# Turning the attention probabilities with VectorE blocks and transfers instead of TensorE transposes

**Profiler page.** The page is one execution under the profiler, slowest core; times in us unless marked ns, Lnnn a source line. Parts: engine busy times, 40 slices in busy tenths (PEclk is TensorE's granted clock), DMA queues, the critical chain, the costliest instruction groups (busy, mean ns, idle before and its releaser), DMA issues.

```text
span 2697.5 us, 61313 instructions
## 1 busy us (share of the span) xinstructions
PE 2570.3 (95%) x20258; PEld 2137.7 (79%) x20258; DVE 2101.4 (78%) x4083; ACT 1782.9 (66%) x6186; POOL 891.0 (33%) x527
## 2 busy tenths in 40 slices
PE   7899999999999999999999999999999999977665
PEld 6788888888888888888888888888888888865554
DVE  5977878777787787877877778777787787875887
ACT  4666666666666666666666666666666666665988
POOL 2133333223233233322323333323232233122877
PEclk9999999999999999999999999999999999988888
DMA  5545545445454454444545445445454454587997
GB/s 218 191 163 184 179 165 191 165 174 188 163 192 166 180 186 168 180 172 167 196 163 183 169 179 194 164 174 181 165 189 166 181 191 155 195 317 309 413 420 286
DMA packets 154767, 538.26 MB, mean 200 GB/s; under 512 B 17554, under 2 KB 50322, under 8 KB 107666
## 3 DMA queue, kind: packets, MB, share of 16 engines
q1 hardware_dynamic: 154514, 534.87, 53.3%
HBM read 425.75 MB, written 109.05 MB: 198 GB/s over the span
## 4 chain that ended last, share of the span: by engine, by line
PE 88%; DVE 3%; ACT 3%; ACTq 2%; issue 2%; POOL 0%; DMA 0%; SPq 0%; DVEq 0%; POOLq 0%
PE bank L541 79%; PE bank L592 8%; ACT bnT L1523 2%; ACTq L1507 2%; ACTq L1523 1%; PE bank L1419 1%; DVE prob L1049 1%; PE bank L1458 0%; DVE prob L1032 0%; DVE x_in L1588 0%; DVE table_area L1604 0%; ACT prob L873 0%; DMA prob<-wqT 0%; DVE abs_max L1060 0%; DVE neg_max L1055 0%
## 5 line engine op out<-in xcount | busy, mean ns | idle before, releaser
L873 ACT ACTIVATE prob<-prob,neg_max 128x128 f32<-128x128 f32 x2024 | 783.1, 395 | 7.8 <-DVE abs_max L1060 7.8
L497 POOL TENSOR_TENSOR norm<-norm,constants 128x1 f32<-128x1 f32 x125 | 68.5, 548 | 1402.0 <-DVE norm L1104 1402.0
L873 ACT ACTIVATION_READ_ACCUMULATOR prob<-prob,neg_max 128x1 f32 x2024 | 392.7, 194 | 0.0
L487 POOL TENSOR_TENSOR moments<-moments,conv 128x1024 f32 x122 | 296.2, 2428 | 233.7 <-ACT conv L920 208.1
L859 ACT ACTIVATE qk<-bank 128x512 f32<-128x512 f32 x256 | 152.6, 597 | 319.5 <-PE bank L541 319.5
L1032 DVE SCALAR_TENSOR_TENSOR prob<-bank,adj_in 128x512 f32<-128x512 f32 x508 | 314.4, 682 | 10.2 <-PE bank L541 10.2
L1049 DVE TENSOR_TENSOR prob<-prob,inv_sum 128x2048 f32<-128x2048 f32 x126 | 291.0, 2309 | 4.3
L1055 DVE TENSOR_REDUCE neg_max<-prob 128x16 f32<-128x2048 f32 x127 | 289.4, 2279 | 0.0
L1060 DVE TENSOR_REDUCE abs_max<-prob 128x16 f32<-128x2048 f32 x127 | 289.3, 2278 | 0.0
L473 POOL TENSOR_TENSOR xT_lo<-xT_in,xT_hi 128x1024 fp32r<-128x1024 f32 x62 | 274.8, 4432 | 5.0
L866 ACT ACTIVATE probT<-bank 128x512 f32<-128x512 f32 x504 | 260.3, 612 | 12.1 <-PE bank L592 12.1
(11 more groups left out here) (179 smaller groups left out, 5912.4 us busy)
## 6 DMA issues: line engine op xcount, KB each, us to landing
expert_hi<-expert_hi_scratch SPq DMA_DIRECT2D x123, 1024.0 KB, 4.8
expert_lo<-expert_lo_scratch SPq DMA_DIRECT2D x123, 1024.0 KB, 6.9
x_in<-x SPq DMA_DIRECT2D x128, 256.0 KB, 2.6
x_scratch<-x SPq DMA_DIRECT2D x128, 256.0 KB, 2.4
conv_in<-conv_scratch SPq DMA_DIRECT2D x32, 1024.0 KB, 11.9
x_in<-x_scratch SPq DMA_DIRECT2D x32, 1024.0 KB, 10.3
out<-x_in SPq DMA_DIRECT2D x32, 1024.0 KB, 13.6
xT_in<-xT SPq DMA_DIRECT2D x63, 512.0 KB, 3.5
```

Of the source, the lines that this page charges most:

```text
L487: pool.tensor_tensor(acc, acc, conv[:, :, :].rearrange("p k d -> p (k d)"), ALU.add).then_inc(moments_added, 1)
L873: last = act.activation(prob[:, par2, h, :], prob[:, par2, h, :], ACT.Exp, bias=neg_max2[:, par2, h:h + 1], scale=2.0, accum_out=row_sum[: ...
```

**Starting point.**

- time, median of 3 runs: 2696.97 us (2695.55 to 2698.09)
- profiled execution, span: 2697.5 us
- busy, share of the span: PE 95%, DVE 78%, ACT 66%, POOL 33%
- chain that ended last: PE 88%, DVE 3%, ACT 3%
- steady stretch, 1000 to 1150 us: busy: PE 150.00, DVE 117.30, ACT 97.97, POOL 45.95 us; TensorE clock 1.00; DMA engines 0.48
- one slot (start of scores to start of the next scores): 18.68 us (1002.82 to 1021.50)
- normalisation, L1049, 128x2048: 2309 ns mean
- copies of the turned probabilities, L866, 128x512: 612 ns mean, 4 a graph
- landing of adjT_in, 64 KB / expert_lo, 1024 KB: 2.3 us / 6.9 us median

**Reference program.**

```python
q, k, v = split_heads(x @ Wq.T), split_heads(x @ Wk.T), split_heads(x @ Wv.T)   # 16 heads of 32
a = einsum('bhnd,bhmd->bhnm', q, k) * scale + 2 * adj
p = softmax(a, axis=-1)                       # rows of zeros give zeros
o = einsum('bhnm,bhmd->bhnd', p, v)           # sums over m
x = layernorm(x + merge_heads(o) @ Wo.T)
# then: a router picks one of 4 experts per graph, x @ expert_w[top1], adj @ that,
# batch norm per expert, relu, residual, layernorm
```

**Modification.** In the slots VectorE turns the normalised probabilities of a graph in 32x32 blocks, in four instructions of 128x512. Each block of 32 partitions then lies in the wrong place, and for each of the four groups j SyncE issues four transfers of 32 partitions x 2 KB that move them into `by_block`, a view of `probT`. TensorE's 16 transposes and ScalarE's four copies of a slot are gone; the product with v reads `by_block` and waits for the transfers. The transposes into `ps_heads` no longer hold back the scores. SyncE's slots are written out instead of looped. The last graph in the tail keeps the old way.

```diff
@@ -106,6 +106,11 @@
         picker = sb("picker", [P, (2 * E - 1) * (P // E)])
         picked = sb("picked", [P, 2, P])
 
+        QUADS = 4
+        BLK = P // QUADS
+        flip = sb("flip", [P, QUADS, HEADS, BLK])
+        by_block = probT[:, :, :].rearrange("p h n -> p (h n)").rearrange("p (i h n) -> p i h n", i=QUADS, h=HEADS)
+
         RING = 10
 
         def over(name, shape, first, dt=F32):
...
@@ -197,6 +202,8 @@
         sum_inverted = sem("sum_inverted")
         zero_rows_out = sem("zero_rows_out")
         normalised = sem("normalised")
+        flipped = sem("flipped")
+        exchanged = [sem(f"exchanged{j}") for j in range(QUADS)]
         last_inverted = sem("last_inverted")
         last_rows_out = sem("last_rows_out")
         last_normalised = sem("last_normalised")
...
@@ -348,6 +355,13 @@
                         "e p c d -> p (e c) d")).then_inc(ld_hi, 16)
                     sp.dma_start(expert_lo[:, :, :].bitcast(F32), expert_lo_dram[bass.ds(e, 1), :, :, :].rearrange(
                         "e p c d -> p (e c) d")).then_inc(ld_lo, 16)
+                b = t - 1
+                if live(b):
+                    for j in range(QUADS):
+                        wait(sp, flipped, QUADS * b + j + 1)
+                        for q in range(QUADS):
+                            sp.dma_start(by_block[BLK * j:BLK * j + BLK, q, :, :],
+                                         flip[BLK * q:BLK * q + BLK, j, :, :]).then_inc(exchanged[j], 16)
                 if isinstance(t, int) and t == B - 4:
                     load_resident(0)
                     load_resident(2)
...
@@ -437,7 +451,7 @@
                 sp.wait_ge(rows_summed, 2)
                 load_place(9)
 
-            run_slots(sp, slot, -4)
+            run_slots_unrolled(slot, -4)
             tail()
             for par in range(2):
                 sp.wait_ge(st_x1[par], 16 * (B // 2))
...
@@ -560,7 +574,6 @@
                         return
                     wait(pe, qk_copied, 2 * C * (i + 1))
                     wait(pe, biased, HPC * t)
-                    wait(pe, probT_copied, C * (t - 1))
                     for c in range(C):
                         for h in range(HPC):
                             rows = slice(HD * h, HD * h + HD)
...
@@ -579,20 +592,6 @@
                         [(w_hi[k][:, j, c * P:(c + 1) * P], w_lo[k][:, j, c * P:(c + 1) * P]) for j in range(C)],
                         [(xT_hi[:, nxt, j, :], xT_lo[:, nxt, j, :]) for j in range(C)]).then_inc(qk_done, 1)
 
-                def turn(c):
-                    b = t - 1
-                    if not live(b):
-                        return
-                    if c == 0:
-                        wait(pe, normalised, b + 1)
-                        if live(t):
-                            wait(pe, biased, HPC * (t + 1))
-                        wait(pe, probT_copied, C * b)
-                    for h in range(HPC):
-                        last = pe.transpose(ps_heads[c][:, h * P:(h + 1) * P],
-                                            prob[:, pv_mod(u, -1, 2), HPC * c + h, :], ident[:, :])
-                    last.then_inc(turned, 1)
-
                 def times_v(c):
                     b = t - 1
                     if not live(b):
...
@@ -600,11 +599,12 @@
                     if c == 0:
                         wait(pe, v_copied, b + 1)
                         wait(pe, y_split, b - 1)
-                    wait(pe, probT_copied, C * b + c + 1)
+                        for j in range(QUADS):
+                            wait(pe, exchanged[j], 16 * QUADS * (b + 1))
                     for h in range(HPC):
                         col = (HPC * c + h) * HD
                         last = mm(ps_c[HD * h:HD * h + HD, c * P:(c + 1) * P],
-                                  v[:, pv_mod(u, -1, 4), col:col + HD], probT[:, HPC * c + h, :], True, True)
+                                  v[:, pv_mod(u, -1, 4), col:col + HD], by_block[:, :, HPC * c + h, :], True, True)
                     if c == C - 1:
                         last.then_inc(pv_done, 1)
 
...
@@ -639,11 +639,6 @@
                         [(xT_hi[:, xpar, j, at:at + P], xT_lo[:, xpar, j, at:at + P])
                          for j in range(C)],
                         [(w_hi["v"][:, j, :], w_lo["v"][:, j, :]) for j in range(C)]).then_inc(v_done, 1)
-                turn(0)
-                turn(1)
-                turn(2)
-                turn(3)
-
                 def adj_times_x1():
                     b = t - 3
                     if live(b):
...
@@ -859,13 +853,6 @@
                         act.activation(units((side + 1) % 2, c, k), src[:, :].rearrange("p (g n) -> p g n", g=4),
                                        ACT.Copy).then_inc(qk_copied, 1)
 
-                def copy_turned(c):
-                    if live(t - 1):
-                        wait(act, turned, C * (t - 1) + c + 1)
-                        wait(act, pv_done, t - 1)
-                        act.activation(probT[:, HPC * c:HPC * (c + 1), :].rearrange("p h n -> p (h n)"),
-                                       ps_heads[c][:, :], ACT.Copy).then_inc(probT_copied, 1)
-
                 def exps(b, par2, h0, h1):
                     if live(b):
                         for h in range(h0, h1):
...
@@ -892,9 +879,6 @@
                     wait(act, v_done, t + 3)
                     wait(act, pv_done, t - 1)
                     act.activation(v[:, pv_mod(u, 2, 4), :], ps_a[:, :], ACT.Copy).then_inc(v_copied, 1)
-                for c in range(C):
-                    copy_turned(c)
-
                 b = t - 3
                 if live(b):
                     y2 = pv_mod(u, -3, 2)
...
@@ -1027,7 +1011,7 @@
                 if live(t):
                     wait(dve, scores_done, t + 1)
                     wait(dve, ld_adj[u % 2], 16 * (half(i, u) + 1))
-                    wait(dve, turned, C * (t - 1))
+                    wait(dve, flipped, QUADS * (t - 1))
                     for h in range(HPC):
                         dve.scalar_tensor_tensor(
                             out=prob[:, u % 2, h:HEADS:HPC, :],
...
@@ -1049,6 +1033,10 @@
                     dve.tensor_tensor(prob[:, p2, :, :], prob[:, p2, :, :],
                                       inv_sum[:, :].unsqueeze(2).to_broadcast([P, HEADS, P]),
                                       ALU.mult).then_inc(normalised, 1)
+                    wait(dve, normalised, b + 1)
+                    for j in range(QUADS):
+                        wait(dve, exchanged[j], 16 * QUADS * b)
+                        dve.transpose(flip[:, j, :, :], prob[:, p2, :, BLK * j:BLK * j + BLK]).then_inc(flipped, 1)
 
                 if live(t):
                     wait(dve, biased, HPC * (t + 1))
```

More of the change, by code:

```diff
@@ L416, in tail @@
                 load_x(L)
-                sp.wait_ge(turned, C * B)
+                sp.wait_ge(turned, 2 * C)
                 load_place(3)
@@ L714, in scores @@
                 pe.wait_ge(biased, HPC * b)
-                pe.wait_ge(probT_copied, C * (b - 1))
                 for c in range(C):
@@ L728, in turn @@
                     pe.wait_ge(last_normalised, c + 1)
-                pe.wait_ge(probT_copied, C * b)
+                    pe.wait_ge(probT_copied, C)
                 for h in range(HPC):
@@ L738, in times_v @@
                 for c in range(C):
-                    pe.wait_ge(probT_copied, C * b + c + 1)
+                    pe.wait_ge(probT_copied, C * (b - L + 1) + c + 1)
                     for h in range(HPC):
@@ L791, in sum_rows @@
                 at = (e * 2 + kind) * D
-                pe.wait_ge(probT_copied, C * B)
+                pe.wait_ge(probT_copied, 2 * C)
                 pe.wait_ge(moments_added, B - 2)
@@ L944, in copy_turned @@
                 for c in range(C):
-                    act.wait_ge(turned, C * b + c + 1)
+                    act.wait_ge(turned, C * (b - L + 1) + c + 1)
                     act.activation(probT[:, HPC * c:HPC * (c + 1), :].rearrange("p h n -> p (h n)"),
@@ L1139, in add_bias @@
                 dve.wait_ge(ld_adj[b % 2], 16 * (b // 2 + 1))
-                dve.wait_ge(turned, C * (b - 1))
+                dve.wait_ge(flipped, QUADS * (b - 1))
                 for h in range(HPC):
@@ L1665 @@
     arrays = {k: np.ascontiguousarray(a) for k, a in arrays.items()}
-    nc = bacc.Bacc("TRN2", target_bir_lowering=False, num_devices=1)
+    nc = bacc.Bacc("TRN2", target_bir_lowering=False, num_devices=1, dynamic_dma_scratch_size=1024)
     ins = [nc.dram_tensor(k, a.shape, F32, kind="ExternalInput").ap() for k, a in arrays.items()]
```

**Predicted.** VectorE's round, 14.61 + 1.30 + 2.47 = 18.38 us, was to replace TensorE as the limit: 0.30 us a slot less, some 37 us over about 125 slots, about half expected lost. Forecast 2,676 us, range 2,645 to 2,770 us.

**After the run.** The kernel now needs 15.7% more time.

The changed kernel takes 3119.45 us (median of 4 runs, 3115.03 to 3129.18) against 2697.53 us before: ratio 1.1569, 95% interval 1.1547 to 1.1592. It is 15.7% slower, 422 us, where 21 us less were forecast, and far outside the range of 2,645 to 2,770 us. The profiled execution took 3129.18 us.

What follows compares the result with a forecast made beforehand.

Steps and rivals of the forecast that it cites:

- TensorE would lose 1.91 us a graph: In TensorE's stream, the 16 transposes go, 1.91 us a graph; TensorE alone would then need about 16.8 us.
- VectorE's round would be 18.38 us: VectorE's work per slot: 14.61 us busy, 1.30 us short gaps, 2.47 us turnings; it becomes the limit, its two waits used up.
- an estimate of 2.47: On VectorE, four turnings of 128x512 add 2.47 us, if an element costs what it does in the bias instructions.
- the exchange loop: Bias, inverses, normalisation, first turning, sixteen issues, landing, products with v, scores, next bias: about 17.2 us, inside 18.4 us.
- the sixteen issues: On SyncE's queue, issues begin 0.43 us apart, as two successive ones did before, so sixteen take 6.9 us.
- the scores: In the exchange loop, TensorE's score products after the products with v were put at 1.17 us.
- Landing: In the exchange loop, the transfers' landing after the sixteen issues was put at 2.3 us.
- The sentence on how it could come out slower: Exchange: issues 0.6 us apart, landing after 3.1 us, loop about 20.7 us, about 2,950 us; chance of slower by over 0.2%: 0.36.
- the margin of 1.2 us between the two loops: The exchange loop, about 17.2 us, was to fit inside VectorE's round of 18.4 us.

**Why the prediction was wrong.**

The main cause of the loss is the sixteen transfers a graph that SyncE issues one after the other. Each takes 0.59 us of the queue, at 16 KB as at 64 KB, and they begin 0.63 us apart: 10.0 us between VectorE's first turned block and the last issue, inside the loop bias, normalisation, turning, exchange, products with v, scores, next bias. With the same bytes in 4 transfers a graph (blocks left on their partitions) the kernel took 2827.25 us instead of 3119.45; with two stalls of VectorE removed from both (a wait for a GpSimd subtraction, which was left out, and a pause at the end of its loop, which was written out), 16 transfers took 3024.74 us and 4 took 2637.80 us. So 292 to 387 us hang on the number of issues, of a loss of 422 us. Sixteen transfers with a quarter of the bytes still took 3083.9 us, and with the sixteen shared between two queues, which keeps the move between partitions, TensorE's wait for them all but vanished (5.3 us from 300 to 2000 us, against 242.5 us from 300 to 2100 us).

Point by point:

- **That TensorE would lose 1.91 us a graph and stop being the limit** was right: it fell from 88% to 15% of the chain that ended last.
- **That VectorE's round would be 18.38 us and become the limit** was right as a size and wrong as a forecast for this kernel. With 4 transfers the undisturbed round measured 18.29 us, and the four turnings took 2.49 us against an estimate of 2.47; that an element costs there what it does in the bias was a guess that came true. But the sum had no term for two stalls that were not there before: its 128x16 product behind GpSimd's subtraction (0.96 us a slot on the mean with 4 transfers) and its pause at the end of its loop (0.47 us a slot). With those two gone as well the kernel took 2637.80 us, 59 us below before.
- **That the exchange loop would be "about 17.2 us, inside 18.4 us"** is the step that failed. It measured 21.05 us in a plain slot and 21.95 us on the mean. The term that was mis-sized is the sixteen issues: 0.43 us between them had been read from two loads out of DRAM, one after the other; these transfers within the SBUF measured 0.63 us, 10.0 us in all instead of 6.9. That is 3.1 of the 3.8 us by which the loop was forecast too short. A second term, the scores, was taken at full clock: 1.17 us became 2.03 to 2.09. TensorE had stood idle for 2 us ahead of the products with v, and behind these it was granted 0.53 and 0.50 of its clock, the 1.2 GHz level. Landing was taken at 2.3 us and measured 2.0 from the start of an issue, 1.5 behind its end.
- **The sentence on how it could come out slower** (issues 0.6 us apart, a loop of 20.7 us, about 2,950 us) had the mechanism; it still had the scores at full clock and no stall of VectorE. The likeliest case should have been put there, because the 0.43 us came from one pair of other transfers, and the margin of 1.2 us between the two loops was smaller than that doubt times sixteen.
- The clock isn't a cause of its own: from 0.90 in the steady stretch of the changed kernel it rose to 0.96 with 4 transfers and to 1.00 with both stalls gone, though TensorE's work was the same in all of them. Behind a wait of TensorE it adds 0.9 us to the loop, in the scores.

On issuing from several engines the Trainium skill (DMA: Bandwidth & Descriptors, section Issuing engines are not separate DMA queues) says that it "will only save the time on the sequencer it takes to initiate the DMA, which is usually small relative to the DMA itself". The first half agrees: with eight issues on SyncE and eight on ScalarE the kernel took 2922.28 us, 197 us less than with all on one. The second half is a poor guide here: one issue of 0.59 us is small beside the 2.0 us from issue to landing, but the landings overlap and the issues of one queue don't, so sixteen of them take 10.0 us.

Left open: what in an issue takes the 0.59 us, and why the two loads out of DRAM took only 0.33 and 0.38 us. The source memory alone isn't it: the load of x out of DRAM, right behind the sixteen, held the queue for 580 ns (median), against 333 ns before the change and 345 ns with 4 transfers, where the queue paused ahead of it. Nor is it the row alone: the first of the sixteen, behind an idle queue, took 0.51 us in the slot at 1024 us. No run here parts the two.

**What to carry to other kernels.**

Count the transfers that lie in a row on one queue inside a loop, and price each with an issue that stands in such a row and moves between the same memories, or give the doubt its full weight: times the number of issues. Their bytes may hardly matter. When the work of a slot is moved from the limiting engine to one that had slack, check the whole loop through the new path, and look for stalls that a shifted order can bring: which of two neighbours starts first, a loop's end. An idle TensorE is a symptom and an extra cost: here the scores behind the wait ran at half clock, 0.9 us a slot.

**What the runs showed of the hardware.**

- A VectorE instruction of 128x16 elements, 0.17 us by itself, took 2.33 us because a GpSimd subtraction of 2.40 us had begun 0.10 us ahead of it. The Trainium skill (SBUF — State Buffer, section Who interferes with whom) states that a VectorE instruction with two SBUF inputs contends with a GpSimd instruction that reads the SBUF, and that the one that comes second is blocked. The trace agrees: this product has two SBUF inputs, and without the subtraction its mean fell from 1,134 to 184 ns and the kernel from 2827.25 to 2709.38 us. Before the change the order was the other way round and GpSimd lost, which is busy for only 33% of the span: VectorE's normalisation, with two SBUF inputs as well, began 0.02 us ahead of the subtraction, and that took a median of 4,539 ns there against 2,397 ns after. One slot of the kernel before:

```profile
1044.67 2.29 DVE L1049 TENSOR_TENSOR prob<-prob,inv_sum 128x2048 f32<-128x2048 f32 x1
```

```profile
1044.69 4.54 POOL L473 TENSOR_TENSOR xT_lo<-xT_in,xT_hi 128x1024 fp32r<-128x1024 f32 x1
```

- The end of VectorE's loop over eight slots cost a pause of 3.7 us (40.7 us over 11 in the kernel with four transfers), and written-out slots were 0.22 us shorter: together 72 us (2709.38 to 2637.80 us). Before the change VectorE looped over its eight slots too, and stood idle there for 0.5 us at most. That slack alone had hidden the pause isn't borne out: in the changed kernel with sixteen transfers VectorE also has idle time in its slots, and yet stands still for 5.3 us at such points (52.6 us over 10). Why the loop before had none is open.
- The issue of a transfer within the SBUF held the SyncE queue for 590 ns (median) at 16 KB and at 64 KB, and 574 ns at 256 KB; on ScalarE's queue 612 ns. Two queues issued at the same time with little loss: 4.95 and 5.29 us for eight each, where sixteen on one took 10.02 us.
